# Six groups of the next chunk's long convolution ahead of the second normalisation's transposes, and the next chunk's x loads ahead of its token loads

### What does this kernel compute?

```python
B, C, F, T = (8, 64, 161, 400)
u = x.transpose(0, 3, 1, 2).reshape(b * t, c, f)
y = _s4d(u, ...)       # y = causal conv of u along c with a kernel of 64 lags per f, + u * Dskip
                       # gelu; Wout (2F x F) over f; y[:F] * sigmoid(y[F:])
x = y.reshape(b, t, c, f).transpose(0, 2, 3, 1) + x
g = sigmoid(conv2d(layernorm(x, w0, b0), Wg, bg, 0))      # 1x1; layernorm over (c, f), per token
x = conv2d(x, Wi, bi, 0)                                  # 1x1
y = conv2d(layernorm(x * g, w1, b1), Wc, bc, 1)           # 3 taps along f
```

### What does the change do?

Groups 10 and 11 of the next chunk move ahead of the first transposes of v, into banks 4 and 5, and groups 12 and 13 take their old place after the second transposes; the one-per-step groups begin with 14 in step 12. The first two groups of the output convolution, which write banks 4 and 5, wait for the `gelu` of groups 10 and 11. ScalarE's order follows: one more `gelu` ahead of its first `norm`, one after `high(0)`, two after `high(1)`. SyncE issues the x loads of the groups 13 to 17 ahead of the first token load, not at its step 1, and the last two at steps 9 and 11 (they were at 10 and 11).

```diff
--- before.py
+++ after.py
@@ -80,10 +80,11 @@
 
 LN1_UNITS = (2, 4, 6)
 LN2_PAIR = (LN1_UNITS[-1], LN1_UNITS[-1] + 1)
-LN2_BANKS = {LN2_PAIR[0] + i: bank for i, bank in enumerate((0, 1, 6, 7))}
-EARLY = 12
+LN2_BANKS = {LN2_PAIR[0] + i: bank for i, bank in enumerate((0, 1, 6, 7, 4, 5))}
+EARLY = 14
 EARLY_LAST = 2
 LEAD = 2
+X_BEHIND, X_AT = 2, {9: 2, 11: 3}
 
 TWO_PI = 6.283185307179586
 assert B == NCORES and NCHUNK * TK == T and NG % XSLOTS == 0 and NG % OSLOTS == 0
@@ -437,15 +438,13 @@
                 if more:
                     for u in range(len(XUNITS)):
                         load_x(j + 1, 0, u)
-                    for u in range(len(XUNITS) - 1):
+                    for u in range(len(XUNITS)):
                         load_x(j + 1, 1, u)
+                    for u in range(X_BEHIND):
+                        load_x(j + 1, 2, u)
                 for step in range(NG + 3):
-                    if more and step == 1:
-                        load_x(j + 1, 1, len(XUNITS) - 1)
-                    for u, (slot, n) in enumerate(XUNITS):
-                        before = XSLOTS + slot + n - 1
-                        if more and step == (before - LEAD if before >= EARLY else 1):
-                            load_x(j + 1, 2, u)
+                    if more and step in X_AT:
+                        load_x(j + 1, 2, X_AT[step])
                     if step >= 3:
                         store(j, step - 3)
                     if more and step < NG:
@@ -701,14 +700,14 @@
                     v = xf[0:TK, 2 * GP * C * g:2 * GP * C * g + C * freqs_of(g)]
                     act.activation(v, v, ACT.Identity, bias=nmr[0:TK, 0:1], scale=rstd[0:TK, 0:1]).then_inc(odd_normed, 1)
 
-                for g in range(LN1_UNITS[1], early - EARLY_LAST - 2):
+                for g in range(LN1_UNITS[1], early - EARLY_LAST - 3):
                     gelu(j + 1, g)
                 act.wait_ge(norm_step_done, LN * j + LN)
                 norm(1)
-                for g in range(max(LN1_UNITS[1], early - EARLY_LAST - 2), early - EARLY_LAST):
+                for g in range(max(LN1_UNITS[1], early - EARLY_LAST - 3), early - EARLY_LAST - 1):
                     gelu(j + 1, g)
                 for g in range(NG):
-                    if early and early - 1 <= g + LEAD - 1 < NG:
+                    if early and early <= g + LEAD - 1 < NG:
                         gelu(j + 1, g + LEAD - 1)
                     high(g)
                     if g % 2 and g + 2 < NG:
@@ -716,7 +715,9 @@
                     if early and g in GATE_AT:
                         gate_high(j + 1, GATE_AT.index(g))
                     if early and g == 0:
-                        for k in range(early - EARLY_LAST, early - 1):
+                        gelu(j + 1, early - EARLY_LAST - 1)
+                    if early and g == 1:
+                        for k in range(early - EARLY_LAST, early):
                             gelu(j + 1, k)
                     if early and g + LEAD - 1 == NG - 1:
                         act.activation(table_load[:, :], half[:, :], ACT.Sigmoid)
@@ -779,8 +780,10 @@
                     pe.wait_ge(first_x_in[g // XSLOTS], 16)
                 if j == 0 and conv_bank(j, g) == 1:
                     pe.wait_ge(out_bias_ready, 1)
-                if j and g in LN2_BANKS:
+                if j and LN2_BANKS.get(g, 0) >= 6:
                     pe.wait_ge(gated_ready, NG * (j - 1) + NG - 1)
+                if j and LN2_BANKS.get(g, 0) in (4, 5):
+                    pe.wait_ge(gated_ready, NG * j)
                 before = conv_bank_before(j, g)
                 if before is not None:
                     pe.wait_ge(gelu_done, NG * j + before + 1)
@@ -938,6 +941,8 @@
                     pe.wait_ge(v_low_ready, NG * j + k + 1 + PRESET)
                     if k >= 2:
                         pe.wait_ge(out_evacuated, NG * j + k - 1 + PRESET)
+                    elif early:
+                        pe.wait_ge(gelu_done, NG * (j + 1) + early - EARLY_LAST - 1 + k)
                     o = ps[:, 4 + k % 2, :]
                     now, last = k % VSLOTS, (k - 1) % VSLOTS
 
```

### What does the profiler show before the change?

The page is one execution under the profiler, slowest core; times in us unless marked ns, Lnnn a source line. Parts: engine busy times, 40 slices in busy tenths (PEclk is TensorE's granted clock), DMA queues, the critical chain, the costliest instruction groups (busy, mean ns, idle before and its releaser), DMA issues.

```text
span 675.5 us, 13878 instructions; the slowest of 8 cores (672.7 to 675.5 us)
## 1 busy us (share of the span) xinstructions
PE 618.1 (92%) x4848; PEld 589.5 (87%) x4848; DVE 462.5 (68%) x1014; ACT 449.9 (67%) x977; POOL 403.6 (60%) x465
## 2 busy tenths in 40 slices
PE   2819898999989999999899999999899999999898
PEld 2219898899889999999889999899889999899887
DVE  8740475768775477768765577778875577688776
ACT  8314776578867666678766766588766676388553
POOL 1140399646466599556366599556375599466364
PEclk9867999999999999999999999999999999999999
DMA  7948700110077510100077600100087300000023
GB/s 190 236 100 138 173 1 1 27 49 1 2 218 213 182 55 1 50 26 1 1 232 222 212 3 1 50 25 2 1 252 220 110 1 1 1 2 0 2 110 138
DMA packets 40252, 54.93 MB, mean 81 GB/s; under 512 B 17766, under 2 KB 29760, under 8 KB 39728
## 3 DMA queue, kind: packets, MB, share of 16 engines
q1 hardware_dynamic: 40064, 51.16, 26.5%
q10 hardware_dynamic: 120, 2.89, 1.9%
HBM read 37.11 MB, written 16.93 MB: 80 GB/s over the span
## 4 chain that ended last, share of the span: by engine, by line
PE 76%; DVE 8%; DMA 6%; POOL 3%; issue 3%; ACT 3%; SPq 1%; DVEq 0%; POOLq 0%; ACTq 0%
PE ps L958 12%; PE ps L789 9%; PE ps L875 6%; PE ps L876 6%; PE ps L877 6%; PE ps L831 5%; PE ps L836 5%; PE ps L832 5%; PE ps L833 5%; PE ps L853 4%; PE ps L933 3%; PE ps L817 3%; PE ps L808 3%; PE ps L892 3%; PE ps L896 3%
## 5 line engine op out<-in xcount | busy, mean ns | idle before, releaser
L495 POOL TENSOR_TENSOR gates<-G,gates 64x256 fp32r<-64x256 f32 x168 | 119.4, 711 | 80.2 <-ACT gates L609 73.4
L516 POOL TENSOR_TENSOR x<-x,turn 100x322 f32<-100x322 f32 x124 | 154.4, 1266 | 19.2 <-DVE turn L1262 18.9
L543 POOL TENSOR_TENSOR parts<-turn,parts 128x400 fp32r<-128x400 f32 (+1 forms) x84 | 85.4, 1018 | 63.6 <-ACT parts L698 62.4
L1262 DVE TENSOR_TENSOR turn<-ps,turn 100x322 f32<-100x322 f32 x128 | 63.2, 494 | 62.0 <-ACT turn L618 61.7
L618 ACT ACTIVATE turn<-ps 100x322 f32<-100x322 f32 x128 | 56.1, 439 | 67.0 <-PE ps L836 66.4
L875 PE MATMUL ps<-gates,parts 128*100 128x256 f32 x324 | 95.4, 294 | 1.9 <-DVE x L1325 1.2
L876 PE MATMUL ps<-gates,parts 128*100 128x256 f32 x324 | 90.9, 280 | 0.0
L789 PE MATMUL ps<-toep,xring 128*100 128x128 f32 x542 | 71.8, 286 | 20.7 <-DMA toep<-kdram 15.9
L877 PE MATMUL ps<-gates,parts 128*100 128x256 f32 x324 | 90.7, 280 | 0.0
L789 PEld LDWEIGHTS ps<-toep,xring 128*100 128x100 f32 x542 | 65.5, 177 | 23.0 <-issue 19.4
L831 PE MATMUL ps<-Wh,parts 128*100 128x322 f32 x256 | 83.7, 327 | 1.3 <-DVE turn L1262 0.9
(11 more groups left out here) (157 smaller groups left out, 1585.0 us busy)
## 6 DMA issues: line engine op xcount, KB each, us to landing
out_dram<-turn SPq DMA_DIRECT2D x80, 200.0 KB, 2.9
xring<-in_xc_dram SPq DMA_DIRECT2D x30, 400.0 KB, 4.7
x<-in_xt_dram SPq DMA_DIRECT2D x60, 192.0 KB
x<-in_xt_dram ACTq DMA_DIRECT2D x1, 2712.0 KB
toep<-kdram SPq DMA_DIRECT2D x8, 224.0 KB, 7.1
xring<-in_xc_dram SPq DMA_DIRECT2D x7, 200.0 KB, 4.7
G<-in_xc_dram SPq DMA_DIRECT2D x1, 1400.0 KB, 28.6
turn<-in_xc_dram SPq DMA_DIRECT2D x1, 1250.0 KB, 30.8
```

The lines of the kernel that those rows point to most:

```text
L495: pool.tensor_tensor(gates[r, GL + at:GL + at + n, r], G[r, GP * g:GP * g + n, :], gates[r, GH + at:GH + at + n, r].bitcast(F32), ALU.subt ...
L516: pool.tensor_tensor(dst, dst, glu[s % 2][0:TK].rearrange("p c f -> p f c"), ALU.add).then_inc(residual_added, 1)
```

### How fast was the old version?

| | us |
|---|---|
| median of 3 runs (lowest, highest) | 681.53 (678.09, 692.48) |
| time of the profiled execution | 677.29 |
| its span on the slowest core | 675.5 |
| TensorE matmul busy | 618.1 (92%) |
| VectorE busy | 462.5 (68%) |
| ScalarE busy | 449.9 (67%) |
| GpSimd busy | 403.6 (60%) |
| chain that ended last | TensorE 76%, VectorE 8%, DMA 6%, GpSimd 3%, issue 3%, ScalarE 3% |

### Faster or slower?

New time over old: 0.9949, so faster.

The changed kernel takes 675.66 us (median of 12 runs), the kernel before 679.66 us in the same rounds. The ratio is 0.9949, with a 95% interval of 0.9935 to 0.9963: 3.5 us faster, between 2.5 and 4.4 us. The prediction said about 2 us, and a time of 679.5 us. A few runs of either kernel were disturbed and are left out of the ratio.

A forecast was written before the change was run, and what follows sets the result against it. TensorE was taken to set the pace where the change acts. 3 x (1.03 - 0.5 - 0.3) = 0.7 us plus 2 x 0.5 = 1 us gave about 2 us of 681.5: 679.5 us, range 675.5 to 683.5 us.

The forecast's parts named there:

- the wait in front: Behind the second normalisation's statistics: two more groups fill TensorE's 1.03 us wait, worth 1.03 us per chunk; transposes 0.73 us later.
- The late third high part: Two gelus ahead of ScalarE's third high part make the third convolution group wait about 0.5 us beyond the shift.
- Steps 10 and 11: These steps lose their Toeplitz filler and wait as the steps before them do; 0.3 us taken for this.
- The store: First output store, 5.49 us, nears 4 us with earlier x loads; its 0.5 us stall goes at two of three boundaries.

### Why was the prediction right on the side and short in size?

**The main cause.** At each of the three boundaries, where a chunk's second normalisation stands and the next chunk's groups are worked (boundary 0 is the first), TensorE had two waits, not one: 1.1 us between the last gate matmul and the first Toeplitz group, and 0.7 to 1.0 us between the last group and the transposes of v. The change frees the two groups that go into PSUM banks 0 and 1 from waiting for the gate, so that six groups (5.4 us) begin at once; they fill the first wait and leave 0.3 to 0.6 us of the second. The transposes begin 0.9 us behind the last statistics step before and after. Two groups of 0.88 us have gone from later steps at no cost in front. The stretch from that step to the last convolution matmul falls from 42.75 to 41.7 us, three times, 3.1 us in the trace and 3.5 us (2.5 to 4.4) in the timed runs. With that one wait put back the transposes began 0.5 to 0.8 us later and 2.1 of the 3.1 us were lost; the kernel was then at 0.9976 of the time before, and not at 0.9949 (the intervals of the two just touch, so the size is the traces').

**Where it was wrong: the wait in front.** The prediction took the four groups of before as starting where they did, let the two new ones fill only the 1.03 us behind them, and put the transposes 0.73 us later. It left out that the diff also narrows the older wait to the banks 6 and 7, and counted nothing for the wait of 1.12 us that the trace of the kernel before shows ahead of the four groups. It also places these groups behind the statistics, where the trace has them begin 3.8 us ahead of the last statistics step. This term was 1.03 us per boundary and is 1.76 us. For the kernel it had in mind the sum came out near: with the wait put back the transposes came 0.48 us later at boundary 1, whose wait of 1.03 us it had used, and 0.77 us at the other two, by the starts of their weight loads. The released wait is no gain alone: without the two extra groups the kernel took 1.0025 of the time before (1.0000 to 1.0050).

**The late third high part: right in kind, too large.** The convolution's input is split in two: ScalarE writes the high part of each group, GpSimd the low part. The prediction said that two gelus ahead of ScalarE's third high part hold the third convolution group 0.5 us beyond the shift. The step with that group grew by 0.30 us, with a new wait of 0.28 us for GpSimd's low part, the next shrank by 0.16 us, so 0.14 us remained. The high part began 5.2 us behind the statistics step, against 4.6 us before, and not 6.6 us as estimated; 0.73 us of the estimate was the shift that did not come, and the other 0.6 us was too much as well.

**Steps 10 and 11: too small.** A step is one turn of the loop over the 21 groups. The prediction took 0.3 us for what the two steps that lose their Toeplitz group would not give back. They gave back 1.19 us (0.85 + 0.34) of the 1.76 us of work that left them, so 0.57 us was lost in them. A new wait of 0.3 us, 20 us behind the last statistics step, is half of it (TensorE waits for VectorE to empty a bank); where the other half went was not looked into.

**These three terms close the sum:** 1.76 - 0.14 - 0.57 = 1.05 us per boundary, where 1.03 - 0.5 - 0.3 = 0.23 us had been forecast; the stretches shrank by 1.02 to 1.07 us.

**The store: the wait went, the gain did not come.** The prediction gave the earlier x loads 1 us in all, for a store that had landed in 5.49 us and held an evacuation; it expected the loads 2 to 4 us earlier and the store near 4 us. By the last statistics step the three loads began 3.6 to 6.3 us earlier at boundary 1 (core 7), and the first store landed there in 1.9 to 2.8 us on the eight cores, where the kernel before had 4.0 to 6.3 us. The store left the chain. But with the x loads moved and nothing else the kernel took 1.0001 of the time before (0.9988 to 1.0014), and the changed kernel with two of the three loads put back took 0.9938 (0.9918 to 0.9959), no more than the changed kernel.

There are two reasons. A wait of 1.0 us follows 16.2 us behind the statistics step, and it shrinks by what an earlier wait delays: on one core of the kernel before, with a store wait of 0.84 us ahead of it, it was 0.23 us, and the stretch was 42.79 us, where the same core without a store wait, at another boundary, took 42.78 us. It did not shrink further, and what a store wait has beyond some 0.8 us costs: with 1.13 and 1.38 us two cores took 43.12 and 43.29 us. One core with 1.69 us took 44.78 us, 2.0 us more, and the granted clock there was 0.81 and 0.76 over two windows of 4 us; 1.86 us on a core of another run, where the clock stayed at 1.00, cost 1.0 us.

And with the loads moved alone, three cores met a store wait of 0.58 to 1.00 us at the end of the same stretch. The changed kernel has this as well, on one core: 0.74 us, and 42.72 us in place of 41.74 us.

**What makes the wait at 16 us.** GpSimd falls behind at step 6, where it prepares two parts of the next chunk's gate weights (1.54 us). It then works two low parts back to back (2.22 us), and VectorE's normalisation, issued 0.04 us behind the first of them, takes 1.30 us in place of 0.54 us and holds the evacuation. With these parts at steps 12, 15 and 18 and not at 6, 9 and 12 the normalisation took 0.54 us and the wait 0.23 us in place of 0.99 us. Only 0.26 us at boundaries 0 and 2 and nothing at boundary 1 came of it, since a wait of 0.6 us for GpSimd appeared near the end and, at boundary 1, four cores waited 0.34 to 0.73 us more at 24 us.

**The forecast as a whole.** The side was right, and the time of 675.66 us lies just inside the range of 675.5 to 683.5 us, 3.8 us below the forecast of 679.5 us. Half of that is the base: the forecast started from the median of three runs, 681.53 us, and over twelve runs the kernel before took 679.66 us. That the time still fell inside the range is in part luck, as two errors in opposite directions helped: at the boundaries 0.7 us were forecast and 3.1 us came, and at the stores 1 us was forecast and nothing beyond the uncertainty came. The traces add up to 3.1 us; the rest of the timed 3.5 us lies within its interval.

### What carries over to other kernels?

Ahead of a filler that is moved into a wait, look for the wait in front of the filler too, and read every line of the diff that guards its buffers: here one narrowed condition decided two thirds of the gain, though it was worth nothing without the extra work. A wait seen in the chain is worth only what a later wait with a releaser of its own cannot take up; compare the same stretch on cores that have the first wait and on cores that have not. Work taken out of a step that TensorE fills can return less than its length: here two groups of 0.88 us gave back 0.85 and 0.34 us.

### What did the runs show of the hardware?

- A fp32 normalisation in SBUF on VectorE (L1345, 100 x 512) took 0.54 us in all 590 records of three kernels (the one before, the changed one and the one with later gate parts) beside which no GpSimd instruction ran, and 1.30 us when it was issued 0.04 us behind the start of a GpSimd addition of 1.05 us. It ended 0.29 us behind that instruction (349.95 + 1.30 against 349.91 + 1.05). All 262 records of the three kernels that began with more than 0.3 us of a GpSimd instruction still to run ended 0.28 to 0.29 us behind it. The same normalisation of 64 columns took 0.30 us, so 448 more columns are 0.23 us and 512 columns 0.27 us (an estimate from the two): by this it passed its columns only when GpSimd was done, and then at full pace. The page "SBUF — State Buffer" of the Trainium skill, section "Who interferes with whom", says of a VectorE instruction in a 2-port mode, which `tensor_scalar` can enter, and GpSimd: "Whoever issues first gets the shared pair for the whole instruction"; the other is blocked and not slowed. The trace agrees, with these numbers; that the normalisation ran in such a mode is inferred from its waiting.
- The granted clock of TensorE can fall behind a single wait of 2.04 us in front of the transposes. With the four groups freed from the gate and nothing moved behind them, it fell in 8 of 24 stretches (six cores at boundary 0, two at boundary 2), and each of these took 1.5 us more. Where the idle time stood in two pieces (1.1 and 0.7 to 1.0 us, the kernel before) the clock stayed at 1.00 behind them on all cores at all three boundaries. At boundary 1 a single wait of 2.33 us lowered it on none of the eight cores, so the length of the wait alone does not decide it.
- Waits late in a stretch show the same. Behind a store wait of 1.69 us the clock fell on core 1 of the kernel before (to 0.81 and 0.76 over two windows of 4 us), and behind a wait of 1.86 us on core 0, in the run with the four groups freed from the gate, it did not.
